# A fused state-space, attention and ternary feed-forward kernel: its opening, the start of its feed-forward and its last tile rearranged

## The edit

- In the first phase's loop one of GpSimd's eight time factors of a double step is computed by VectorE, in the step u = 1, and both moment instructions of the text rows stand in the step u = 0.
- The twelve transposes of batch 0 go to four PSUM banks, one for each 128 columns, instead of one bank; the key projection's part c waits for copy c alone.
- The two rows of ones in the key stacks are written by GpSimd before its first part3 instead of by VectorE before the first maxima.
- The two probability buffers change places: the first now lies outside the buffer of the normalised rows, and ScalarE's wait for the stores of these rows stands before the second group's probabilities.
- On GpSimd the centring of tile 1's rows stands before both normalisations of batch 7. On VectorE invert_all(2) stands behind row_moments of tile 1, and invert_all(3) one slice earlier in tile 0.
- The second of the three last output projections goes to the bank OA, and no longer waits for the addition of the first.
- In the last tile the maximum over 2048 hidden columns is taken over 1536 after slice 2 and over 512 after slice 3.

```diff
@@ -159,6 +159,13 @@
         s_txt = m.sem("text_loaded")
         aw_rows = [("wqT", r) for r in range(4)] + [("wkT", 0), ("wvT", 0)] + [("woT", r) for r in range(4)]
         slot = lambda n: 3 - n % 4
+        DVE_TIME_FACTOR = (1, HH - 1, 1)
+        LF, UF = 2 * HH, 2 * HH
+        def time_factor(eng, h, u, hh, v):
+            return eng.tensor_tensor(
+                fac[2 + v][:, u, hh, :].rearrange("p (h i j) -> p h i j", h=KSTEP, i=NI),
+                tb[:, v, 0, h, :].unsqueeze(3).to_broadcast([128, KSTEP, NI, 8]),
+                tb[:, v, 1, h, :].unsqueeze(2).to_broadcast([128, KSTEP, NI, 8]), ALU.mult)
         with nc.Block() as block:
             @block.sync
             def _(sp):
@@ -195,10 +202,8 @@
                         for hh in range(HH):
                             h = bass.ds(k * 2 * KSTEP + u * KSTEP + hh * HP, KSTEP)
                             for v in range(2):
-                                nc.gpsimd.tensor_tensor(
-                                    fac[2 + v][:, u, hh, :].rearrange("p (h i j) -> p h i j", h=KSTEP, i=NI),
-                                    tb[:, v, 0, h, :].unsqueeze(3).to_broadcast([128, KSTEP, NI, 8]),
-                                    tb[:, v, 1, h, :].unsqueeze(2).to_broadcast([128, KSTEP, NI, 8]), ALU.mult).then_inc(s_fu, 1)
+                                if (u, hh, v) != DVE_TIME_FACTOR:
+                                    time_factor(nc.gpsimd, h, u, hh, v).then_inc(s_fu, 1)
 
             @block.vector
             def _(dve):
@@ -301,6 +306,9 @@
                                 tt(fac[v][:, u, hh, :].rearrange("p (h c a) -> p h c a", h=KSTEP, c=NB),
                                    CD[:, v, :].rearrange("p (c h) -> p h c", c=NB)[:, h, :].unsqueeze(3).to_broadcast([128, KSTEP, NB, NA]),
                                    G[:, h, :].unsqueeze(2).to_broadcast([128, KSTEP, NB, NA]), ALU.mult).then_inc(s_fl, 1)
+                        if u == DVE_TIME_FACTOR[0]:
+                            hh, v = DVE_TIME_FACTOR[1:]
+                            time_factor(nc.vector, bass.ds(k * 2 * KSTEP + u * KSTEP + hh * HP, KSTEP), u, hh, v).then_inc(s_fl, 1)
 
                 for k in range(2):
                     for u in range(2):
@@ -309,8 +317,10 @@
                 with dve.Fori(2, NK) as k:
                     for u in range(2):
                         factors(k, u)
-                        t = bass.ds(k * 2 + u - 4, 1)
-                        nc.vector.bn_stats(P["st"][:, t, :], P["TX"][:, t, :])
+                        if u == 0:
+                            for j in range(2):
+                                t = bass.ds(k * 2 + j - 4, 1)
+                                nc.vector.bn_stats(P["st"][:, t, :], P["TX"][:, t, :])
 
                 dve.wait_ge(s_abs, 12)
                 for q in range(0, 16, 2):
@@ -423,8 +433,8 @@
                 pe.wait_ge(s_ac, 10)
                 with pe.Fori(0, NK) as k:
                     for u in range(2):
-                        pe.wait_ge(s_fl, k * 8 + u * 4 + 4)
-                        pe.wait_ge(s_fu, k * 8 + u * 4 + 4)
+                        pe.wait_ge(s_fl, k * (2 * LF + 1) + u * (LF + 1) + LF)
+                        pe.wait_ge(s_fu, k * (2 * UF - 1) + u * (UF - 1) + UF)
                         pe.wait_ge(s_kc, k * 2 + u + 1)
                         for h in range(KSTEP):
                             for q, (a, b) in enumerate(((0, 2), (0, 3), (1, 2), (1, 3))):
@@ -479,7 +489,7 @@
             at[0] += n
             names = "abc"[:len(shape)]
             return part.rearrange(f"p ({' '.join(names)}) -> p {' '.join(names)}", **dict(zip(names, shape)))
-        pr = [carve(5, GRP, SEQ), m.sb("pr1", [128, 5, GRP, SEQ])]
+        pr = [m.sb("pr0", [128, 5, GRP, SEQ])[:], carve(5, GRP, SEQ)]
         os_ = [carve(2, SEQ) for _ in range(2)]
         xw = m.sb("xw", [128, 4 * (SEQ + TAIL) + 3 * L])
         xT = xw[:, 0:4 * (SEQ + TAIL)].rearrange("p (c t) -> p c t", c=4)
@@ -502,6 +512,7 @@
         OA = m.ps("OA", [128, 512])
         PJ = m.ps("PJ", [128, 512])
         MT = OA[0:NT, 384:512]
+        PF = [PJ[:], R[:, 0, :], R[:, 1, :], ST[0][:, 0, :]]
         H0, TX, st = P["H0"], P["TX"], P["st"]
         NTI, HID, HALF = NB * SEQ // 128, 2048, 1024
         wst = [carve(HALF) for _ in range(2)]
@@ -516,7 +527,7 @@
         dT = [qp[:].rearrange("p n s t -> p (n s t)")[:, 0:8 * L].rearrange("p (k f) -> p k f", k=8),
               xw[:, 0:4 * L].bitcast(BF16).rearrange("p (k f) -> p k f", k=8)]
         p0 = pr[0].rearrange("p k j t -> p (k j t)")
-        p1 = pr[1][:].rearrange("p k j t -> p (k j t)")
+        p1 = pr[1].rearrange("p k j t -> p (k j t)")
         ha, hf, hc, sg, oo = [[p0[:, (2 * k + i) * L:(2 * k + i + 1) * L] for i in range(2)] for k in range(5)]
         xq = [p0[:, 10 * L + L // 2 * i:10 * L + L // 2 * (i + 1)].bitcast(BF16) for i in range(2)]
         xqT = [p0[:, 11 * L + L // 2 * i:11 * L + L // 2 * (i + 1)].bitcast(BF16).rearrange("p (c t) -> p c t", c=4) for i in range(2)]
@@ -896,15 +907,15 @@
 
                     if c == 0:
                         wait(pe, c_x, c_x.this(0))
-                    else:
-                        wait(pe, c_xT, c_xT.this(0, c))
                     for part, (t0, tn) in enumerate(((0, 96), (96, 96), (NH, 128))):
-                        ins = nc.tensor.transpose(PJ[:, t0:t0 + tn], xb[0:tn, part, 128 * c:128 * c + 128], P["ident"][0:tn, 0:tn])
+                        ins = nc.tensor.transpose(PF[c][:, t0:t0 + tn], xb[0:tn, part, 128 * c:128 * c + 128], P["ident"][0:tn, 0:tn])
                     ins.then_inc(c_xp.sem, 1)
 
-                def project(b, n, c, par=0, has_before=False):
-
-                    if c == 0:
+                def project(b, n, c, par=0, has_before=False, first=False):
+
+                    if first:
+                        wait(pe, c_xT, c_xT.this(b, c + 1))
+                    elif c == 0:
                         if n == 0:
                             wait(pe, c_xT, c_xT.this(b))
                         else:
@@ -929,7 +940,7 @@
                     if i == 2:
                         ins.then_inc(c_vp.sem, 1)
 
-                def project_out(b, par, k, c, has_after):
+                def project_out(b, par, k, c, has_after, final=False):
 
                     order = ("tails", 0, 1) if par else (0, 1)
                     if k >= len(order):
@@ -938,6 +949,9 @@
                     if c == 0:
                         if k == 0:
                             wait(pe, c_an, c_an.this(b))
+                        elif final:
+                            if k == 2:
+                                wait(pe, c_hm, c_hm.this(b))
                         elif order[k - 1] == "tails":
                             wait(pe, c_hm, c_hm.this(b))
                         else:
@@ -945,7 +959,7 @@
                         if has_after and k < 2:
                             wait(pe, c_r1, c_r1.this(b + 2, 4 + k))
                     tokens = tl[:, c, :] if tile == "tails" else aT[par][:, c, 128 * tile:128 * tile + 128]
-                    ins = mm(PJ[:], tokens, P["woT"][:, c, :], start=(c == 0), stop=(c == 3))
+                    ins = mm(OA[:] if final and k == 1 else PJ[:], tokens, P["woT"][:, c, :], start=(c == 0), stop=(c == 3))
                     if c == 3:
                         if tile == "tails":
                             ins.then_inc(c_wm.sem, 2)
@@ -1037,7 +1051,7 @@
                     transpose_first(c)
                 for n in range(3):
                     for c in range(4):
-                        project(0, n, c)
+                        project(0, n, c, first=n == 0)
                 for i in range(3):
                     values(0, i)
                 for p in range(2):
@@ -1087,7 +1101,7 @@
 
                 def project_tile(k):
                     for c in range(4):
-                        project_out(NB - 1, 1, k, c, False)
+                        project_out(NB - 1, 1, k, c, False, True)
 
                 for gp in range(2):
                     for ch in range(3):
@@ -1107,9 +1121,9 @@
                 def copy_x(b, c, first=False):
                     wait(act, c_xp, c_xp.this(b, c + 1))
                     if first:
-                        nc.scalar.copy(xT[:, c, 0:128], PJ[:, 0:128])
-                        nc.scalar.copy(xT[:, c, 128:HEAD], PJ[:, NH:SEQ])
-                        tail = PJ[:, 128:NH]
+                        nc.scalar.copy(xT[:, c, 0:128], PF[c][:, 0:128])
+                        nc.scalar.copy(xT[:, c, 128:HEAD], PF[c][:, NH:SEQ])
+                        tail = PF[c][:, 128:NH]
                     else:
                         nc.scalar.copy(xT[:, c, 0:HEAD], PJ[:, 0:HEAD])
                         tail = PJ[:, HEAD:SEQ]
@@ -1142,6 +1156,8 @@
                         T = lambda c: has(1) and copy_x(b + 1, c)
                         A1 = lambda n: has(1) and part1(b + 1, n)
```

(36 more changed lines are left out.)

## What the kernel has to compute

```python
# 1. state-space kernel: 8 x 192 rows of 512
dtA = A * dt[:, None]                       # A = -exp(inv_A_real) + i A_imag, 192 x 64
C = (B * x) * (exp(dtA) - 1) / A
h = 2 * einsum('chn,hnl->chl', C, exp(dtA[:, :, None] * arange(512))).real
h = concatenate([h, txt], axis=1)           # 8 x 320 x 512
# 2. attention: 32 query heads, 8 key heads, head size 16
n = layernorm(h)
q, k, v = n @ Wq.T, n @ Wk.T, n @ Wv.T      # 512, 128 and 128 columns
weights = softmax(16 ** -0.5 * q @ k.T)     # for each of 8 batches and 32 heads, 320 x 320
h = h + (weights @ v) @ Wo.T + bo
# 3. feed-forward with ternary weights and 8-bit rows, 512 -> 2048 -> 512
def qlinear(x, w):
    wq, ws = clip(round(w / scale), -1, 1), scale      # scale = mean|w| + 1e-5
    s = max(|x|, axis=-1) / 127 + 1e-5                 # one scale for each row
    return (clip(round(x / s), -128, 127) @ wq.T) * s * ws
x = layernorm(h)
h = h + qlinear(silu(qlinear(x, w_gate)) * qlinear(x, w_up), w_down)
```

## Baseline

| | |
|---|---|
| median of 3 runs | 1003.26 us (999.86 to 1004.75) |
| time of the profiled execution | 1003.2 us |
| its span | 1001.4 us |
| TensorE (PE) busy | 877.2 us, 88% |
| VectorE (DVE) busy | 729.3 us, 73% |
| ScalarE (ACT) busy | 566.9 us, 57% |
| GpSimd (POOL) busy | 206.4 us, 21% |
| chain that ended last | PE 57%, DVE 18%, issue 5%, ACT 4%, POOL 1%, DMA 1% |

### Its profile

How to read it: one execution, slowest core, us unless ns; L and a number is a source line. 1 busy time by engine, 2 the same in 40 slices (tenths; PEclk the granted TensorE clock), 3 DMA queues, 4 the chain that set the end, 5 groups by cost and what they waited for, 6 DMA issues and landing times.

```text
span 1001.4 us, 19135 instructions
## 1 busy us (share of the span) xinstructions
PE 877.2 (88%) x6458; PEld 436.7 (44%) x6458; DVE 729.3 (73%) x1560; ACT 566.9 (57%) x847; POOL 206.4 (21%) x272
## 2 busy tenths in 40 slices
PE   3329956899999998999999999998886999999996
PEld 2228843454454443444544544542222444444442
DVE  5876557666778686687876767767546699999993
ACT  6935345455565664666664556654553466666664
POOL 0039612001011111111110110110014243443321
PEclk9559968699899999999999999998798999999999
DMA  5095046534366574574654543534551354444453
GB/s 194 2 371 173 1 136 192 157 95 126 109 169 180 158 199 127 144 197 142 160 184 115 157 137 106 158 115 140 153 159 52 85 136 115 118 134 110 110 112 98
DMA packets 146888, 138.39 MB, mean 138 GB/s; under 512 B 78400, under 2 KB 112000, under 8 KB 146304
## 3 DMA queue, kind: packets, MB, share of 16 engines
q1 hardware_dynamic: 144448, 132.88, 46.8%
q10 hardware_dynamic: 2368, 4.59, 1.4%
HBM read 81.79 MB, written 38.54 MB: 120 GB/s over the span
## 4 chain that ended last, share of the span: by engine, by line
PE 57%; DVE 18%; issue 5%; ACT 4%; POOL 1%; DMA 1%; DVEq 0%; SPq 0%; ACTq 0%; POOLq 0%
PE attention_PJ L920 10%; PE attention_R L841 8%; PE attention_ST L861 8%; PE attention_OA L877 7%; PE attention_PJ L948 7%; PE attention_ST L1057 6%; PE attention_OA L879 3%; DVE attention_sc L1533 3%; DVE attention_mx L1357 3%; DVE attention_pr L1521 3%; PE attention_PJ L1065 3%; PE attention_PJ L928 2%; PE attention_PJ L892 1%; DVE attention_sc L1496 1%; DVE room L1372 1%
## 5 line engine op out<-in xcount | busy, mean ns | idle before, releaser
L1357 DVE TENSOR_REDUCE attention_mx<-attention_R 128x1 f32<-128x320 f32 x640 | 281.8, 481 | 143.9 <-PE attention_R L841 140.8
L841 PE MATMUL attention_R<-attention_ks,attention_qs 96*128 96x320 bf16 x640 | 156.9, 313 | 21.9 <-DVE attention_mx L1357 13.0
L1151 ACT ACTIVATE attention_pr<-attention_ST 128x640 f32<-128x640 f32 x160 | 112.2, 703 | 96.6 <-PE attention_ST L861 94.7
L1151 ACT ACTIVATE room<-attention_ST 128x640 f32<-128x640 f32 x160 | 112.6, 705 | 89.2 <-PE attention_ST L861 82.4
L861 PE MATMUL attention_ST<-attention_qs,attention_ks 98*128 98x320 bf16 (+1 forms) x768 | 146.8, 313 | 1.3 <-ACT attention_pr L1151 0.8
L841 PEld LDWEIGHTS attention_R<-attention_ks,attention_qs 96*128 96x128 bf16 x640 | 56.2, 99 | 150.5 <-DVE attention_mx L1357 83.0
L1281 POOL TENSOR_TENSOR attention_qp<-attention_rr,attention_qp 128x320 bf16<-128x320 f32 x40 | 31.7, 791 | 358.5 <-ACT attention_qp L1126 358.5
L920 PE MATMUL attention_PJ<-attention_xw,wqT 128*128 128x320 f32 x256 | 95.4, 473 | 4.9 <-DVE attention_rr L1350 3.4
L1057 PE MATMUL attention_ST<-gT,room 128*128 128x512 bf16 x320 | 84.0, 386 | 3.6 <-DVE attention_pr L1521 2.4
L1265 ACT ACTIVATE room<-attention_ST,attention_sc 128x512 f32<-128x512 f32 x80 | 54.6, 682 | 57.1 <-PE attention_ST L1057 57.1
L1057 PE MATMUL attention_ST<-uT,room 128*128 128x512 bf16 x320 | 83.2, 383 | 0.0
(11 more groups left out here) (211 smaller groups left out, 1418.3 us busy)
## 6 DMA issues: line engine op xcount, KB each, us to landing
attention_qs<-parts_scratch SPq DMA_DIRECT2D x192, 80.0 KB, 2.8
outs_scratch<-room SPq DMA_DIRECT2D x32, 320.0 KB, 2.6
room<-h_scratch SPq DMA_DIRECT2D x40, 256.0 KB, 3.2
parts_scratch<-attention_qp SPq DMA_DIRECT2D x40, 240.0 KB, 2.4
room<-outs_scratch SPq DMA_DIRECT2D x32, 160.0 KB
attention_aT<-outs_scratch SPq DMA_DIRECT2D x32, 160.0 KB
out_dram<-room SPq DMA_DIRECT2D x20, 256.0 KB, 3.2
room<-in_L_ffn_w_gate_dram SPq DMA_DIRECT2D x4, 1024.0 KB, 9.1
```

Source lines behind the costliest of these rows:

```text
L841: mm(R[:, k, 0:SEQ], qsf[p][0:KR, 128 * t:128 * t + 128], ks[par][0:KR, 2 * p + t // 10, :], start=True, stop=True).then_inc(c_m.sem, 1)
L1151: nc.scalar.activation(pr[p % 2][:, unit // 2, 2 * (unit % 2):2 * (unit % 2) + 2, :], ST[n % 2][:, :, 0:SEQ], ACT.Exp).then_inc(c_e.sem, 1)
L1357: nc.vector.reduce_max(mx[p % 2][:, t:t + 1], R[:, t % 2, 0:SEQ], axis=AX.X).then_inc(c_mr.sem, 1)
```

## On the chip

The kernel now needs 1.7% less time.

| | before | after |
|---|---|---|
| median | 1002.64 us (4 runs, 999.86 to 1004.75) | 985.76 us (4 runs, 984.84 to 986.86) |
| span of the profiled execution | 1001.4 us | 985.1 us |
| ratio of the times | | 0.9825, 95% interval 0.9805 to 0.9845 |
| TensorE, VectorE, GpSimd busy | 877.2, 729.3, 206.4 us | 873.0, 731.0, 207.7 us |

The kernel became 1.75% faster, 16.9 us by the medians and 16.3 us in the two profiled spans. The page of the changed kernel shows hardly any work removed; what went is waiting.

What follows compares the result with a forecast made beforehand. The prediction took the kernel as a TensorE pipeline for most of its span, held up in places by other engines; 1.5 + 8 + 3.3 + 1.5 = 14 us off 1003.3 gave 989, predicted as 989.5 us, range 983.5 to 997.5.

Steps and rivals of the forecast that it cites:

- the sum of 14 us: Whole kernel: 1.5 us first phase, 8 us opening, 3.3 us feed-forward's start, 1.5 us last tile; from 1003.3 to 989 us.
- Transposes in four banks: Opening: of 5.95 us from first transpose to key projection about 2.7 us go; only the last part waits for its copy.
- Rows of ones: Opening, just before the first maximum: the 2.19 us leave VectorE's path, and GpSimd is idle when it takes them.
- The danger named in the forecast: Opening: GpSimd's writes take several times VectorE's 2.19 us each, holding back part3 and the key stack; end at about 1009 us.
- First exponential no longer behind a store: Opening: ScalarE no longer waits 3.16 us for the store of the last normalised rows before the first exponential.
- Order at the hand-over: Feed-forward's start: moments that stood at 765.01 us come about 3.3 us earlier, as the second normalisation moves forward.
- Second bank: Feed-forward's start: the spare bank keeps TensorE fed while VectorE works; no gain beyond the 3.3 us shared with the order.
- I count 3.3 us once: Feed-forward's start: new order and spare bank together enter the sum as a single 3.3 us.
- One time factor on VectorE: First phase: TensorE waited 2.2 us for GpSimd's time factors; moving one of eight to VectorE returns about 1.5 us.
- Maximum of the last tile in two parts: Last tile: of 2.30 us of maximum on the chain, 0.6 us and 0.2 us to combine stay; 1.5 us less.

## Afterwards

### Why the prediction was right, and where its terms were off

The main cause of the 16.3 us is that TensorE no longer stops in two places, and that it keeps or regains its full clock there. The first is the opening: with four PSUM banks for the transposes of batch 0 the key projection starts 2.4 us instead of 5.95 us after the first transpose, and the banks alone brought the opening forward by 6.5 us (whole kernel: 0.992, 0.9889 to 0.995). Of these, 1.5 us are the early return of the clock, which one trace of three with the old opening also had. The second is the hand-over: with a second bank for the output projections the wait of 4.92 us and the slow 5.75 us after it (3.60 at the full clock) are gone, and this bank alone shortened the stretch between tiles 0 and 2 by 7.2 us (0.9926, 0.9891 to 0.9962).

The forecast was 989.5 us with a range from 983.5 to 997.5, and 985.76 was measured. Most of the waits named did go, but that the sum of 14 us (its terms give 14.3) came near was partly luck, as terms that were too large stood beside terms that were too small:

- **Transposes in four banks: forecast 2.7 us, measured 5.7 in the whole change.** The step was that the last part of the key projection still waits for its copy. No part of it had to wait: the projection followed the transposes at once, and its end came 4.1 us earlier. The other 1.5 us were not in the forecast at all: the next projection ran in 2.44 us instead of 3.98. The trace has the granted clock at 0.50, that is 1.2 GHz, from 135 to 150 us in the kernel before, and at 0.87 already from 140 to 145 us in the changed kernel, after TensorE had been busy without a break from 135.2 us on. The Trainium skill, "TensorE: Matmul & The Clock Gate", section "What's actually happening", has it that "the default state is throttled, and activity releases the throttle"; the trace agrees. That the four banks were needed for it is not shown: with only the second bank for the output projections, and the old opening, the clock was at 0.85 from 145 to 150 us and this projection took 2.42 us as well.
- **Rows of ones: forecast 2.2 us, measured 2.9.** The memset of 2.19 us had 0.59 us of issue before it, which left with it. GpSimd wrote each of the two in 2.23 us, between 135.7 and 140.2 us, and its first product of a split projection (part3) came at 143.3 us, so nothing waited for them. The danger named in the forecast, that these writes take several times VectorE's 2.19 us, did not arise.
- **First exponential no longer behind a store: forecast 3.2 us, measured 0.5.** This step failed: the length of a transfer that stood on the chain was counted as the gain. While ScalarE waited, TensorE computed the score rows and scores of the next unit, and afterwards the second exponential followed without a gap; with the wait removed, ScalarE waited 1.85 us for those scores instead. With the two buffers exchanged back alone, the changed kernel had a ratio of 0.9827 to the kernel before, against 0.9825 of the whole change; its interval, 0.9747 to 0.9906, is too wide to tell 0.5 us from 3.2, so the 0.5 rests on the two traces.
- **Order at the hand-over: forecast 3.3 us; 3.2 us for the moments as forecast, 4.2 us for the stretch between tiles 0 and 2 when made alone.** The moments of tile 2 came 3.2 us earlier beyond the start of the stretch. With the order alone TensorE's wait before the second output projection was still 3.42 us, and the eight matmuls after it took 5.40 us.
- **Second bank: forecast as part of the same 3.3 us, measured 7.2 us alone and 9.0 us with the order.** "I count 3.3 us once" was the largest error of the sum, 5.7 us. TensorE's wait was for an addition that stands late in VectorE's queue, behind a scale and a rounding of tile 2's rows, and VectorE was busy the whole time; the bank takes that dependence away altogether. Two kernels with only parts of the new opening and the old hand-over needed the same time for this stretch as the kernel before, within 0.2 us. The rows that show it were in the chain of waits of the kernel before: the second output projection at 774.15 us with 5.75 us for eight matmuls, and the same work at 781.63 us with 3.43 us. The 2.3 us between them were the clock (0.67 from 775 to 780 us, 1.00 from 780 to 785).
- **One time factor on VectorE: forecast 1.5 us, measured about 0.5.** The loop of the first phase, from the first matmul of its first group to the last, took 52.7 us before, 52.3 in the changed kernel and 52.0 in the changed kernel with the two probability buffers exchanged back; in the four other kernels, all with the old loop, 52.6 to 52.9. Once the loop runs evenly, two steps take 8.52 us instead of 8.63. The wait for GpSimd inside the loop that was to shrink, 2.2 us, did not: it is 3.4 us in the changed kernel. GpSimd has one product of 1.07 us less in every second step, but its next product beside VectorE's took 1.51 to 1.56 us each time, so half of it came back (last section). The moved factor was not tried alone, so that it makes even the 0.5 us is not shown.
- **Maximum of the last tile in two parts: forecast 1.5 us, measured 0.7.** The chain of waits of the changed kernel at its end (start, duration, what) shows why (before, the whole maximum stood there with 2.30 us):

```profile
962.79 1.74 PE attention_ST L1071 x8
...
965.28 0.76 DVE room L1538
...
966.06 1.75 DVE attention_sc L1549
967.82 0.67 DVE room L1538
...
968.51 0.70 DVE attention_sc L1553
...
969.23 0.17 DVE attention_sc L1555
...
975.36 6.39 PE attention_PJ L1079 x16
```

  (L1549 is the maximum over 1536 columns, L1553 the one over 512, L1538 the product of gate and up.) The forecast took the first part (1.75 us for 1536 columns) to be hidden. ScalarE ended the last silu at about 967.0 us, so the last product (L1538) could have started then; it started at 967.8 us, behind that maximum. From the end of the gate and up products at the top of this view to the first rounding it took 5.28 us instead of 5.97. Then the last 16 matmuls took 6.39 us instead of 5.33, and the 0.7 us were gone. That loss does not belong to the change: these 16 matmuls took 5.15 us in the changed kernel with the two probability buffers exchanged back, and from 5.0 to 6.2 us in four kernels with other parts of the change and the old last tile, with a mean granted clock of 0.83 down to 0.67 over the last 10 us.

Of the 18.0 us that were won by the copy of tile 2's transposed rows, 16.3 reached the end: 1.3 us were lost over the tiles 3 to 19, by amounts that also wander by about a microsecond in the other kernels, and 0.4 us in the last tile.

### What to carry to other kernels

A wait on the chain is worth its length only if the engine that feeds it was standing still too: look at what that engine did meanwhile, and at how long the waiting engine idles for it once the wait is gone. Here 3.39 us of waiting for a store were worth about 0.5 us. Where TensorE waits for another engine to empty a PSUM bank, and a second bank is free, take it: the gain here was the wait plus what the matmuls behind it lost to the lower clock (4.92 + 2.15 us, against 7.2 measured), and the trace shows that second part as the same form of matmul with two durations. When two parts of a change act on the same wait, price both alone and together (4.2, 7.2 and 9.0 us here), and don't count the one for the other. Before a faster matmul is put down to a change, look for it in a trace of a kernel that lacks the change.

### What the runs showed of the hardware

**A gap after the same work sometimes costs the clock and sometimes not.** Where the batch loop goes from its first iteration to its second, at about 397 us of the kernel before, the chain of waits has about 2.8 to 3.0 us of issue in every trace, after the same work. What follows differs. In windows of 5 us (busy us of TensorE, its weight loads, VectorE, ScalarE and GpSimd, then TensorE's granted clock, the DMA share and GB/s), the kernel that changes only the order of VectorE's and GpSimd's work at the hand-over:

```profile
395.00:400.00 5.00, 2.69 (x12) 0.98 (x10) 1.29 (x3) 1.29 (x4) 1.00 (x2) 0.96 0.26 72
400.00:405.00 5.00, 4.70 (x24) 1.58 (x25) 1.90 (x6) 0.78 (x2) 0.00 (x0) 0.50 0.32 100
405.00:410.00 5.00, 5.00 (x22) 2.05 (x20) 1.78 (x4) 3.73 (x8) 0.00 (x0) 0.50 0.84 200
410.00:415.00 5.00, 5.00 (x20) 2.27 (x20) 1.70 (x5) 1.39 (x5) 0.00 (x0) 0.50 0.05 15
```

and the changed kernel with the two probability buffers exchanged back, at the same work:

```profile
385.00:390.00 5.00, 3.44 (x17) 1.45 (x16) 2.05 (x4) 1.02 (x2) 1.00 (x2) 1.00 0.16 55
390.00:395.00 5.00, 4.02 (x36) 1.58 (x36) 2.97 (x8) 2.58 (x7) 0.00 (x0) 1.00 0.28 87
```

In the first the clock stays at 0.50 (1.2 GHz) for three windows, though TensorE is busy through them, in the second it never falls from 1.00 (2.4 GHz). Measured against the trace of before, this one place cost 6.6 us with only the order at the hand-over changed, 4.9 with only the opening changed, 4.8 with only the second bank for the output projections, 1.3 in the changed kernel, 0.1 with only the four banks of the opening and nothing in the changed kernel with the probability buffers exchanged back. The runs of the kernel before spread from 998.79 to 1011.46 us; a jump of this size is enough for half of that spread, but which executions had it is known only for the profiled ones. What decides it was not tried.

**VectorE and GpSimd slow each other at the moved product.** The moved time factor on VectorE, at its first and at its fifth use in the changed kernel's timeline:

```profile
67.99 1.42 DVE L165 TENSOR_TENSOR ssm_e<-ssm_tb 128x512 f32<-128x512 f32 x1
...
106.14 0.68 DVE L165 TENSOR_TENSOR ssm_e<-ssm_tb 128x512 f32 x1
```

and GpSimd's products beside them:

```profile
67.79 1.07 POOL L165 TENSOR_TENSOR ssm_facU<-ssm_tb 128x512 f32 x1
68.82 1.52 POOL L165 TENSOR_TENSOR ssm_e<-ssm_tb 128x512 f32 x1
...
106.19 1.55 POOL L165 TENSOR_TENSOR ssm_facU<-ssm_tb 128x512 f32 x1
```

At 67.99 us VectorE starts while GpSimd is at work and takes 1.42 us; at 106.14 us it starts 0.05 us ahead of GpSimd and takes 0.68 us. In both cases GpSimd's next product takes about 0.5 us more than its usual 1.07. The Trainium skill, "SBUF — State Buffer", section "Who interferes with whom", says that a VectorE instruction with two inputs in SBUF contends with a GpSimd instruction that reads SBUF, that the shared port pair is an exclusive lock, and that the issue order decides who blocks. The trace agrees: the one that starts second is the longer one at 106 us, and at 68 us first VectorE and then GpSimd are held up. VectorE's own state factors, whose one input (CD) lies in PSUM, took 0.68 us, and GpSimd's products took 1.07 us beside them as well as when VectorE stood still.
